# Dilated attention: values in residue order, copied by transfers inside SBUF in place of a second projection

## The chip, the core and the metric

The kernel runs on one core of a Trainium2 chip. The metric is the device time of one execution in microseconds (us), and lower is better. The engines named here are PE (TensorE matmul), PEld (TensorE weight load, which overlaps PE), DVE (VectorE), ACT (ScalarE), POOL (GpSimd) and SP (SyncE, which in this kernel issues nearly all transfers). A "q" behind an engine's name, as in SPq, is its sequencer, where DMA issues and waits appear.

## What is computed

The program runs four layers, each an attention-like part and a feed-forward part, over 2 x 1024 tokens of width 128. Only the attention of the last layer is changed. Cut to what matters, with sequence length S = 1024, 16 heads of width 64 and B = 2 sequences:

```python
q, k, v = x @ w_q, x @ w_k, x @ w_v            # 128 -> 16 heads of 64, f32
local   = same segment of 64 tokens
dilated = (diff > 0) & (diff % 4 == 0) & (diff <= 256)
scores  = q @ k^T / 8, masked to local | dilated
out     = softmax(scores) @ v ; then @ w_o
```

A token's place modulo 4 is its residue. A far key counts for a query only if both have the same residue.

## The kernel before

`dilated_attention` handles two heads at a time: 8 head pairs, 2 sequences b, so 16 passes, numbered n = 2 * pair + b. A pass has 8 query tiles of 128 tokens (KT = 8), and the code for one query tile is called a slot here, i = 0 to 7. The engines run their own written-out order of slots, tied together by semaphores that count up over the whole stage. Tokens in a tile are sorted by residue in advance (`xr`, 4 groups of 32 rows).

In slot i of pass n, PE does in this order: the scores of tile i (L1667 for the tile's own 128 keys, L1673 for the far keys, by residue); the transposes of the probabilities of tile i-1, first head (`turn`, L1686); the product of the probabilities of tile i-2 with the values (`weigh`, L1696 for the own keys, and for every fourth tile L1704 for the far keys of four tiles together); a part of the projections of pass n+1 (`project`, L1650 and L1657); and the transposes of tile i-1, second head. DVE finds the row maximum (L1826), negates it (L1829), inverts the sum (L1835), divides (L1842) and copies the turned own block out of PSUM (L1847). ACT takes the exponential (L1757) and copies the turned far blocks (`farT`, L1765).

The projections of a pass are a list `PROJ`, two 512-token halves of each kind. Kinds q and k are one matmul each (L1650). Kind v makes the values of eight tiles in residue-sorted tile order, V[b] (L1657, weights from `xr`). Kind r makes the same values a second time in the order that the far product wants, VR[b]: partition = one quarter of tiles by 32 tokens, for each half and residue. Its matmuls (L1657, too) read as weights every fourth column of `g.xnT`. `IN_SLOT` says in which slot which entry is done:

```python
PROJ = [(which, c) for which in "qkvr" for c in range(2)]
IN_SLOT = [[0], [1], [2], [3], [4, 5], [], [6], [7]]
```

ACT copies q and v out of PSUM (L1747, L1750), DVE copies k and r (L1818, L1820). The semaphore `copied` counts these copies, `projected` counts the projections. The scores of a pass's tile 0 wait until all projections of the pass are copied. VR is read by L1704 only, in slot 5 (tiles 0 to 3) of the pass and in slot 1 of the next pass (tiles 4 to 7).

The weights of a head pair, one tile `w` of 192 KB with a single buffer, are loaded by SP (L1637) when all projections of the pair before are done. That is in slot 7 of pass 2 * pair. They are first needed by projection 0 in slot 0 of pass 2 * pair + 1, which already works for the next pair. There are 7 such loads beside the first.

Of the kernel before, what the change touches and what calls it, by code (L numbers as in the profile page):

```python
# [24 lines left out]
P = 128  # L25
D = 128
B = 2
T = 1024
NT = B * T
TILES = NT // P  # L30
CH = 512
# [373 lines left out]
KT = T // P  # L405
# [1144 lines left out]
PAIRS = 8  # L1550
HEAD3 = 64
SEGMENT = 64
STRIDE = 4
REACH = STRIDE * SEGMENT
RES = P // STRIDE
# [14 lines left out]
def dilated_attention(nc, g, W, outT):  # L1570
# [5 lines left out]
    s = open_scope(nc, g)  # L1576
    ps = g.ps
# [3 lines left out]
    with s.ctx:  # L1581
        w = s.sb("w3", [P, 3, P])
        mask = s.sb("mask3", [P, KT, WIDE])
        xr = s.sb("xnT_by_residue", [P, NT])
        Q = [s.sb(f"Q3_{b}", [P, T]) for b in range(B)]
        K = [s.sb(f"K3_{b}", [P, T]) for b in range(B)]
        V = [s.sb(f"V3_{b}", [P, KT, P]) for b in range(B)]
        VR = [s.sb(f"VR3_{b}", [P, 2, STRIDE, P]) for b in range(B)]
# [9 lines left out]
        wloaded = s.sem("da_weights")  # L1598
        cleared = s.sem("da_cleared")
        permuted = s.sem("da_permuted")  # L1600
        projected = s.sem("da_projected")
        copied = s.sem("da_copied")
        sc = s.sem("da_scores")
        mxd = s.sem("da_max")
        maxd = s.sem("da_masked")
# [6 lines left out]
        av = s.sem("da_weighed")  # L1612
# [11 lines left out]
                return n, b, i - k  # L1624
            return None if isinstance(n, int) and n == 0 else (n - 1, 1 - b, i - k + KT)

        PROJ = [(which, c) for which in "qkvr" for c in range(2)]
        NPROJ = len(PROJ)
        IN_SLOT = [[0], [1], [2], [3], [4, 5], [], [6], [7]]

        @block.sync
        def _(sp):
            sp.dma_start(w[:], W["wqkv"][0]).then_inc(wloaded, 16)
            sp.dma_start(mask[:], W["mask"]).then_inc(const, 16)
            with sp.Fori(0, PAIRS - 1) as hp:
                sp.wait_ge(projected, hp * 2 * NPROJ + 2 * NPROJ)
                sp.dma_start(w[:], W["wqkv"][bass.ds(hp + 1, 1)].rearrange("a p s n -> (a p) s n")).then_inc(wloaded, 16)  # L1637
            sp.wait_ge(wloaded, 16 * PAIRS)
            sp.wait_ge(const, 16)

        @block.tensor
        def _(pe):
            def project(n, b, j, bank):

                which, c = PROJ[j]
                if j == 0:
                    pe.wait_ge(wloaded, (n // B) * 16 + 16)
                if which in "qk":
                    a = b * T + c * CH
                    mm = nc.tensor.matmul(ps[:, bank, :], w[:, "qk".index(which), :], xr[:, a:a + CH], start=True, stop=True)  # L1650
                else:
                    for k in range(4):
                        if which == "v":
                            rows = xr[:, b * T + (4 * c + k) * P:b * T + (4 * c + k + 1) * P]
                        else:
                            rows = g.xnT[:, b * T + c * CH + k:b * T + (c + 1) * CH:STRIDE]
                        mm = nc.tensor.matmul(ps[:, bank, k * P:(k + 1) * P], rows, w[:, 2, :], start=True, stop=True)  # L1657
                mm.then_inc(projected, 1)

            def scores(n, b, qt):  # L1660
                u = 2 * qt
                if qt == 0:
                    pe.wait_ge(copied, n * NPROJ + NPROJ)
                at_least(pe, maxd, n * UN + u)
                rows = [slice(HEAD3 * h, HEAD3 * (h + 1)) for h in range(2)]
                for h in range(2):
                    nc.tensor.matmul(ps[:, h, 0:P], Q[b][rows[h], qt * P:(qt + 1) * P], K[b][rows[h], qt * P:(qt + 1) * P],  # L1667
                                     start=True, stop=True)
                c0, c1 = halves(qt)[0], halves(qt)[-1] + 1
                by_residue = K[b][:, c0 * CH:c1 * CH].rearrange("p (t r m) -> p r t m", r=STRIDE, m=RES)  # L1670
                for r in range(STRIDE):
                    for h in range(2):
                        mm = nc.tensor.matmul(ps[RES * r:RES * (r + 1), h, P:P * (1 + c1 - c0)],  # L1673
                                              Q[b][rows[h], qt * P + RES * r:qt * P + RES * (r + 1)], by_residue[rows[h], r],
                                              start=True, stop=True)
                        if r == STRIDE - 1:
                            mm.then_inc(sc, 1)

            def turn(n, b, qt, h):
                u = 2 * qt + h  # L1680
                pe.wait_ge(divd, n * UN + (u + 1))
                at_least(pe, ev_dve, n * UN + u)
                at_least(pe, ev_act, n * UN + u)
                for k in range(width(qt) // P):
                    bank, at = (TB, 0) if k == 0 else (TB + 1, k - 1)
                    mm = nc.tensor.transpose(ps[:, bank, at * P:(at + 1) * P], probs[qt % 2][h][:, k * P:(k + 1) * P], g.ident[:])  # L1686
                mm.then_inc(tr, 1)

            def weigh(n, b, qt):
                pe.wait_ge(ev_dve, n * UN + (2 * qt + 2))  # L1690
                pe.wait_ge(ev_act, n * UN + (2 * qt + 2))
                half = qt // HALF
                if qt % HALF == 0:
                    at_least(pe, oc, n * 2)
                for h in range(2):
                    mm = nc.tensor.matmul(ps[HEAD3 * h:HEAD3 * (h + 1), OB + half, qt % HALF * P:(qt % HALF + 1) * P],  # L1696
                                          V[b][:, qt, HEAD3 * h:HEAD3 * (h + 1)], ownT[qt % 2][h][:],
                                          start=(qt % HALF == 0), stop=False)
                if qt % HALF == HALF - 1:
                    for r in range(STRIDE):  # L1700
                        for c in range(2):
                            for h in range(2):
                                dst = ps[HEAD3 * h:HEAD3 * (h + 1), OB + half, :].rearrange("p (t r m) -> p r t m", r=STRIDE, m=RES)[:, r]
                                mm = nc.tensor.matmul(dst, VR[b][:, c, r, HEAD3 * h:HEAD3 * (h + 1)],  # L1704
                                                      farT[h][:, c, r, half * HALF:(half + 1) * HALF, :],
                                                      start=False, stop=(r == STRIDE - 1 and c == 1))
                mm.then_inc(av, 1)

            def slot(n, b, i, more):
                last, older = before(n, b, i, 1), before(n, b, i, 2)  # L1710
                scores(n, b, i)
                if last:
                    turn(*last, 0)
                if older:
                    weigh(*older)
                if more:
                    for j in IN_SLOT[i]:
                        pe.wait_ge(copied, (n + 1) * NPROJ + max(j - 1, 0))
                        project(n + 1, 1 - b, j, PB + j % 2)
                if last:  # L1720
                    turn(*last, 1)

            pe.wait_ge(permuted, 1)
            for j in range(NPROJ):
                project(0, 0, j, j)
            for i in range(2):
                slot(0, 0, i, True)
            with pe.Fori(0, PAIRS - 1) as hp:
                for i in range(2, B * KT + 2):
                    slot(hp * B + i // KT, i // KT % B, i % KT, True)  # L1730
            for i in range(2, B * KT):
                slot((PAIRS - 1) * B + i // KT, i // KT, i % KT, i < KT)
            end = B * PAIRS - 1
            turn(end, 1, KT - 1, 0)
            weigh(end, 1, KT - 2)
            turn(end, 1, KT - 1, 1)
            weigh(end, 1, KT - 1)

        @block.scalar
# [71 lines left out]
        def _(dve):  # L1811
            def copy_projected(n, b, j, bank):

                which, c = PROJ[j]
                dve.wait_ge(projected, n * NPROJ + (j + 1))
                dve.wait_ge(copied, n * NPROJ + j)
                if which == "k":
                    nc.vector.tensor_copy(K[b][:, c * CH:(c + 1) * CH], ps[:, bank, :]).then_inc(copied, 1)  # L1818
                else:
                    nc.vector.tensor_copy(VR[b][:, c], ps[:, bank, :].rearrange("p (r d) -> p r d", d=P)).then_inc(copied, 1)  # L1820

            def largest(n, b, qt, h):

# [25 lines left out]
            def slot(n, b, i, more):  # L1849
# [14 lines left out]
                if last:  # L1864
                    copy_turned(*last, 1)
                for j in IN_SLOT[i] if more else []:
                    if PROJ[j][0] in "kr":
                        copy_projected(n + 1, 1 - b, j, PB + j % 2)

            dve.wait_ge(const, 16)  # L1870
            nc.vector.tensor_copy(xr[:].rearrange("p (t r m) -> p t r m", r=STRIDE, m=RES),
                                  g.xnT[:].rearrange("p (t m r) -> p t r m", r=STRIDE, m=RES)).then_inc(permuted, 1)
            for j in range(NPROJ):
                if PROJ[j][0] in "kr":
                    copy_projected(0, 0, j, j)
            for i in range(2):
                slot(0, 0, i, True)
# [254 lines left out]
```

## Time and profile before

| | before |
|---|---|
| median of 3 runs | 2193.54 us (2188.48 to 2199.94) |
| profiled execution: its time | 2195.26 us |
| profiled execution: its span | 2193.5 us |
| mean granted TensorE clock | 0.928 |
| PE busy / DVE busy / ACT busy over the span | 1712.5 / 1347.1 / 860.4 us |
| stage of the dilated attention | about 1535 to 2065 us |
| packets of the transfers on SP's queue | 39280, 59.11 MB |

A busy PE is a modelled figure: matmuls are pipelined and consecutive ones overlap in the records. The span is the profiled execution from its first to its last instruction. The granted clock is a share of TensorE's full 2.4 GHz.

### The profile page before, as it was taken

How to read it: one execution, taken by the hardware profiler on the slowest of the kernel's cores; microseconds unless marked ns; L12 is line 12 of the kernel's file. 1: busy time of each engine (PE TensorE's matmuls, PEld its weight loads, DVE VectorE, ACT ScalarE, POOL GpSimd, SP SyncE). 2: the span in 40 equal slices, each digit the busy share in tenths (PEclk: the TensorE clock that was granted, in tenths of full speed). 3: DMA queues.
4: the chain of work that ended last, by engine and by line, in shares of the span. 5: the costliest groups of instructions: out<-in, count | busy, mean ns of one | idle time of the engine just before them, and what ended most of it. 6: DMA issues, size and time to landing. Idle time of an engine off the chain costs nothing. (4 is left out here: it accounts for less than half of the span.)

```text
span 2193.5 us, 32208 instructions
## 1 busy us (share of the span) xinstructions
PE 1712.5 (78%) x9537; PEld 862.4 (39%) x9594; DVE 1347.1 (61%) x3208; ACT 860.4 (39%) x1911; POOL 424.6 (19%) x296
## 2 busy tenths in 40 slices
PE   3888778658656665366666999996999999999797
PEld 2333333323612222122222444443566566666443
DVE  3666666732289998366776454455667667767433
ACT  1233323211333232267777222221455555555322
POOL 0555544430066663200000000000000000000000
PEclk9999999969889898579999899998999999999799
DMA  3000000020622120311110200000000000000100
GB/s 125 1 0 0 0 0 0 0 73 5 213 89 73 68 67 10 81 26 18 25 29 4 103 0 0 0 0 33 5 5 0 4 4 4 4 4 1 35 0 19
DMA packets 40357, 61.86 MB, mean 28 GB/s; under 512 B 7920, under 2 KB 21840, under 8 KB 40080
## 3 DMA queue, kind: packets, MB, share of 16 engines
q1 hardware_dynamic: 39280, 59.11, 9.2%
q0 software_dynamic: 1024, 2.10, 0.3%
q8 instruction: 26, 0.43, 0.1%
q14 instruction: 27, 0.22, 0.0%
HBM read 53.72 MB, written 7.47 MB: 28 GB/s over the span
## 5 line engine op out<-in xcount | busy, mean ns | idle before, releaser
L987 DVE TENSOR_TENSOR gu<-act_g,ps 128x512 f32<-128x512 f32 x184 | 126.3, 686 | 266.5 <-PE ps L950 189.7
L968 ACT ACTIVATE act_g<-ps 128x512 f32<-128x512 f32 x216 | 129.0, 597 | 353.7 <-PE ps L946 353.5
L937 PE MATMUL ps<-hid,wd 128*128 128x512 f32 x432 | 228.0, 610 | 9.9 <-DVE hid L989 8.9
L946 PE MATMUL ps<-xnT,wg 128*128 x432 | 230.3, 616 | 6.2 <-PEq L722 5.4
L691 DVE TENSOR_REDUCE negmax<-ps 128x1 f32<-128x1024 f32 (+7 forms) x256 | 184.3, 747 | 74.0 <-PE ps L602 29.5
L1757 ACT ACTIVATE probs<-masked,negmax 128x256 f32<-128x256 f32 (+1 forms) x256 | 143.9, 562 | 192.9 <-DVE negmax L1829 192.9
L653 ACT ACTIVATE probs<-ps,negmax 128x1024 f32<-128x1024 f32 (+7 forms) x256 | 187.1, 739 | 69.8 <-DVE negmax L691 69.8
L948 PE MATMUL ps<-xnT,wu 128*128 x368 | 194.5, 611 | 0.0
L1265 POOL TENSOR_TENSOR drive<-du,b_spread 128x1024 f32<-128x1024 f32 x64 | 150.3, 2353 | 186.6 <-DMA b_spread<-b_rows 107.2
L1211 PE MATMUL ps<-read,ident 128*128 128x512 f32 x256 | 135.3, 656 | 58.8 <-DVE read L1291 58.8
L602 PE MATMUL ps<-Q,K 128*128 128x512 bf16 (+3 forms) x360 | 98.9, 341 | 74.3 <-ACT probs L653 73.0
L1287 DVE TENSOR_TENSOR_SCAN state<-ps,drive 128x1024 f32<-128x1024 f32 x64 | 146.6, 2290 | 16.2 <-ACT ps L1249 9.1
L1686 PE MATMUL ps<-ident,probs 128*128 128x128 f32 x640 | 123.7, 292 | 13.4 <-ACT farT L1765 10.1
L1249 ACT ACTIVATE ps<-delta,A 128x1024 f32<-128x1024 f32 x64 | 71.6, 1118 | 151.3 <-DVE state L1287 151.2
L989 DVE TENSOR_TENSOR hid<-gu,ps 128x512 f32<-128x512 f32 x184 | 126.3, 687 | 6.4
L1826 DVE CUSTOM_DVE_ANT_0 masked<-ps,mask 128x256 f32<-128x256 f32 (+1 forms) x256 | 122.0, 477 | 1.0 <-PE ps L1673 1.0
L946 PEld LDWEIGHTS ps<-xnT,wg 128*128 128x128 f32 x432 | 82.4, 197 | 96.8 <-issue 91.0
L1847 DVE COPY ownT<-ps 128x128 f32<-128x128 f32 x256 | 73.4, 287 | 74.5 <-PE ps L1686 74.4
L1686 PEld LDWEIGHTS ps<-ident,probs 128*128 128x128 f32 x640 | 74.3, 149 | 102.5 <-issue 55.6
L768 POOL MEMSET combT<- 128x2048 bf16 x3 | 5.4, 1804 | 559.8 <-POOLq L1581 538.3
L937 PEld LDWEIGHTS ps<-hid,wd 128*128 128x128 f32 x432 | 83.2, 195 | 76.6 <-issue 57.8
L602 PEld LDWEIGHTS ps<-Q,K 128*128 128x128 bf16 x384 | 36.3, 99 | 193.7 <-ACT probs L653 150.1
(245 smaller groups left out, 2940.0 us busy)
## 6 DMA issues: line engine op xcount, KB each, us to landing
b_spread<-b_rows SPq DMA_DIRECT2D x32, 512.0 KB, 3.6
w<-in_L_w SPq DMA_DIRECT2D x32, 256.0 KB, 4.1
wg<-in_L_wg SPq DMA_DIRECT2D x13, 256.0 KB, 4.7
wd<-in_L_wd SPq DMA_DIRECT2D x13, 256.0 KB, 4.8
qk_parts<-parts SPq DMA_DIRECT2D x8, 384.0 KB, 2.8
Q<-qk_parts SPq DMA_DIRECT2D x48, 64.0 KB
K<-qk_parts SPq DMA_DIRECT2D x48, 64.0 KB
wu<-in_L_wu SPq DMA_DIRECT2D x11, 256.0 KB, 5.7
```

What stands on the lines that cost most here:

```text
L602: mm = nc.tensor.matmul(ps[:, bank + half, a % CH:CH], K[e][:, h, jt * P:(jt + 1) * P], Q[e][:, h, a:b], start=True, stop=not diag)
L653: nc.scalar.activation(probs[:, u % PR, jt * P:T], src, ACT.Exp, bias=negmax[:, u % PR:u % PR + 1], accum_out=total[:, u % PR:u % PR + 1]) ...
L691: nc.vector.tensor_reduce(negmax[:, u % PR:u % PR + 1], src, AX.X, ALU.max, negate=True).then_inc(mx, 1)
L937: nc.tensor.matmul(ps[:, OB, :], wd[:, f, :], hid[:, f % 2, :], start=(f == 0), stop=(f == FT - 1)).then_inc(down, 1)
L946: nc.tensor.matmul(ps[:, GB + f % 2, :], wg[:, f, :], g.xnT[:, where], start=True, stop=True).then_inc(up, 1)
L948: nc.tensor.matmul(ps[:, UB + f % 2, :], wu[:, f, :], g.xnT[:, where], start=True, stop=True)
L968: nc.scalar.activation(act_g[:, f % 2, :], ps[:, GB + f % 2, :], ACT.Silu).then_inc(silud, 1)
L1211: mm = nc.tensor.matmul(ps[:, Y + 2 * k + half, :], g.ident[:], read[:, e, k, half * CH:(half + 1) * CH], start=False, stop=False, skip_gr ...
L1265: nc.gpsimd.tensor_tensor(drive[:, e % 2, k, :], t.du[:, k, b * T:(b + 1) * T], bsp[:, e, :], ALU.mult).then_inc(drived, 1)
L1287: nc.vector.tensor_tensor_scan(state[:, k, :], wide(DB), drive[:, e, k, :], 0.0, ALU.mult, ALU.add).then_inc(scand, 1)
L1686: mm = nc.tensor.transpose(ps[:, bank, at * P:(at + 1) * P], probs[qt % 2][h][:, k * P:(k + 1) * P], g.ident[:])
L1757: nc.scalar.activation(probs[qt % 2][h][:, 0:m], masked[h][:, 0:m], ACT.Exp, bias=negmax[:, u:u + 1], accum_out=total[:, u:u + 1]).then_in ...
```

## The change

The kind r is taken out of the list of projections, with its matmuls on PE and its copies on DVE. In its place SP copies V[b] into VR[b] after the values of a pass have been copied out of PSUM: 16 transfers for each pass, one for each pair of a residue r and a quarter t. A transfer reads 32 partitions of V and writes 32 partitions of VR, with two pieces of 128 floats (512 bytes) in each, 32 KB in all. SP's loop over head pairs is written out. The load of the next pair's `w` stands behind the 32 transfers of the pair's two passes in SP's program. PE gets a wait on `regrouped[b]` in front of each group of L1704. The second half of v moves from slot 4 to slot 6.

```diff
+        regrouped = [s.sem(f"da_values_regrouped{b}") for b in range(B)]
+        MOVES = 16 * STRIDE * STRIDE
...
-        PROJ = [(which, c) for which in "qkvr" for c in range(2)]
+        PROJ = [(which, c) for which in "qkv" for c in range(2)]
         NPROJ = len(PROJ)
-        IN_SLOT = [[0], [1], [2], [3], [4, 5], [], [6], [7]]
+        IN_SLOT = [[0], [1], [2], [3], [4], [], [5], []]

         @block.sync
         def _(sp):
+            def regroup(n, b):
+
+                sp.wait_ge(copied, n * NPROJ + NPROJ)
+                if not isinstance(n, int) or n >= 2:
+                    sp.wait_ge(av, n * KT - KT)
+                for r in range(STRIDE):
+                    for t in range(STRIDE):
+                        sp.dma_start(VR[b][RES * t:RES * (t + 1), :, r, :],
+                                     V[b][RES * r:RES * (r + 1), t:KT:STRIDE, :]).then_inc(regrouped[b], 16)
+
             sp.dma_start(w[:], W["wqkv"][0]).then_inc(wloaded, 16)
             sp.dma_start(mask[:], W["mask"]).then_inc(const, 16)
-            with sp.Fori(0, PAIRS - 1) as hp:
-                sp.wait_ge(projected, hp * 2 * NPROJ + 2 * NPROJ)
-                sp.dma_start(w[:], W["wqkv"][bass.ds(hp + 1, 1)].rearrange("a p s n -> (a p) s n")).then_inc(wloaded, 16)
+            for hp in range(PAIRS):
+                for b in range(B):
+                    regroup(hp * B + b, b)
+                if hp < PAIRS - 1:
+                    sp.wait_ge(projected, hp * 2 * NPROJ + 2 * NPROJ)
+                    sp.dma_start(w[:], W["wqkv"][hp + 1]).then_inc(wloaded, 16)
             sp.wait_ge(wloaded, 16 * PAIRS)
+            for b in range(B):
+                sp.wait_ge(regrouped[b], MOVES * PAIRS)
...
                     for k in range(4):
-                        if which == "v":
-                            rows = xr[:, b * T + (4 * c + k) * P:b * T + (4 * c + k + 1) * P]
-                        else:
-                            rows = g.xnT[:, b * T + c * CH + k:b * T + (c + 1) * CH:STRIDE]
+                        rows = xr[:, b * T + (4 * c + k) * P:b * T + (4 * c + k + 1) * P]
...
                 if qt % HALF == HALF - 1:
+                    pe.wait_ge(regrouped[b], (n // B) * MOVES + MOVES)
                     for r in range(STRIDE):
...
-                if which == "k":
-                    nc.vector.tensor_copy(K[b][:, c * CH:(c + 1) * CH], ps[:, bank, :]).then_inc(copied, 1)
-                else:
-                    nc.vector.tensor_copy(VR[b][:, c], ps[:, bank, :].rearrange("p (r d) -> p r d", d=P)).then_inc(copied, 1)
+                nc.vector.tensor_copy(K[b][:, c * CH:(c + 1) * CH], ps[:, bank, :]).then_inc(copied, 1)
```

## Rows read from the trace of the kernel before

**Rows 1.** Stretch: length; busy PE, PEld, DVE, ACT, POOL; granted clock; DMA share, GB/s.
```profile
1600.00:1700.00 100.00, 95.40 (x1027) 63.05 (x1025) 69.33 (x309) 53.98 (x168) 0.00 (x0) 0.98 0.01 2
```

**Rows 2.** Groups by line and shape, stage alone: busy us, mean ns, idle before.
```profile
L1657 PE MATMUL ps<-w,xnT 128*128 128x128 f32 x256 | 67.9, 409 | 0.0
...
L1657 PE MATMUL ps<-w,xnT_by_residue 128*128 128x128 f32 x256 | 32.7, 281 | 0.0
...
L1820 DVE COPY VR<-ps 128x512 f32<-128x512 f32 x32 | 21.8, 681 | 4.1 <-PE ps L1657 4.1
```

**Rows 3.** Timeline of PE, pass 6: start, length, line, tiles, count, idle before.
```profile
1737.72 0.49 PE L1667 MATMUL ps<-K,Q 64*128 64x128 f32 x4 [1.06 <-DVE VR L1820]
...
1739.26 1.13 PE L1650 MATMUL ps<-xnT_by_residue,w 128*128 128x512 f32 x2
...
1748.90 0.49 PE L1667 MATMUL ps<-K,Q 64*128 64x128 f32 x4
...
1752.48 0.49 PE L1667 MATMUL ps<-K,Q 64*128 64x128 f32 x4
...
1756.65 0.49 PE L1667 MATMUL ps<-K,Q 64*128 64x128 f32 x4
...
1760.74 0.49 PE L1667 MATMUL ps<-K,Q 64*128 64x128 f32 x4
...
1764.78 0.49 PE L1667 MATMUL ps<-K,Q 64*128 64x128 f32 x4
...
1769.73 0.63 PE L1667 MATMUL ps<-K,Q 64*128 64x128 f32 x4 [1.06 <-DVE VR L1820]
```

**Rows 4.** Timeline of PE, pass 15, the last: slots without any projection.
```profile
2051.94 0.49 PE L1667 MATMUL ps<-K,Q 64*128 64x128 f32 x4
...
2054.62 0.52 PE L1686 MATMUL ps<-ident,probs 128*128 128x128 f32 x3 [0.96 <-ACT farT L1765]
2055.07 0.49 PE L1667 MATMUL ps<-K,Q 64*128 64x128 f32 x4
...
2057.64 0.41 PE L1686 MATMUL ps<-ident,probs 128*128 128x128 f32 x2 [0.96 <-ACT farT L1765]
```

**Rows 5.** Timeline of all engines, start of the stage.
```profile
1540.59 0.58 ACT L1750 COPY V<-ps 128x512 f32<-128x512 f32 x1 [0.31 <-PE ps L1657]
...
1545.06 0.49 PE L1667 MATMUL ps<-K,Q 64*128 64x128 f32 x4 [0.78 <-DVE VR L1820]
```

**Rows 6.** Timeline of ACT, pass 6, slot 4: both halves of v copied.
```profile
1757.03 1.27 ACT L1750 COPY V<-ps 128x512 f32<-128x512 f32 x2
```

**Rows 7.** Timeline of SP's queue: issues of transfers, several stretches.
```profile
40.52 0.42 SPq L265 DMA_DIRECT2D wup<-in_L_wup  x1
40.99 0.42 SPq L265 DMA_DIRECT2D wdown<-in_L_wdown  x1
...
465.14 8.84 SPq L1047 DMA_DIRECT2D dispatch<-zero_rows  x16
...
923.60 2.02 SPq L414 DMA_DIRECT2D Q<-qk_parts  x6
...
1768.62 0.33 SPq L1637 DMA_DIRECT2D w<-in_L_wqkv  x1
```

**Rows 8.** DMA issues by line: count, KB of each, median us to landing.
```profile
w<-in_L_wqkv SPq DMA_DIRECT2D x8, 192.0 KB, 2.3
...
dispatch<-zero_rows SPq DMA_DIRECT2D x16, 64.0 KB, 1.9
```

**Rows 9.** Weight loads by line, stage alone: idle time before them, last column.
```profile
L1704 PEld LDWEIGHTS ps<-farT,VR 128*64 128x64 f32 x1024 | 59.6, 142 | 0.0
...
L1696 PEld LDWEIGHTS ps<-ownT,V 128*64 128x64 f32 x512 | 26.2, 139 | 23.1 <-issue 22.4 <-DVE ownT L1847 0.7
```

**Rows 10.** Stretches, columns as in rows 1.
```profile
1704.60:1708.70 4.10, 4.05 (x29) 1.90 (x30) 2.04 (x11) 1.35 (x5) 0.00 (x0) 0.58 0.16 46
1737.70:1740.70 3.00, 2.98 (x30) 1.38 (x30) 1.91 (x11) 0.99 (x4) 0.00 (x0) 1.00 0.00 0
...
2037.00:2058.00 21.00, 15.46 (x212) 9.26 (x210) 15.27 (x72) 11.50 (x37) 0.00 (x0) 1.00 0.01 2
```

More of the change, by code:

```diff
@@ L1866, in slot @@
                 for j in IN_SLOT[i] if more else []:
-                    if PROJ[j][0] in "kr":
+                    if PROJ[j][0] == "k":
                         copy_projected(n + 1, 1 - b, j, PB + j % 2)
@@ L1873, in _ @@
             for j in range(NPROJ):
-                if PROJ[j][0] in "kr":
+                if PROJ[j][0] == "k":
                     copy_projected(0, 0, j, j)
```

## The prediction

> **What bounds the kernel now.** I read first the page's slices, to find the stage, and then the busy time of a stretch inside it: PE is busy for 95.4 of 100 us at a granted clock of 0.98, DVE for 69 and ACT for 54 [rows 1]. That looks like a stage bound by PE, from which 1 us of matmul less is 1 us less. The timeline says it more exactly, so I went through it slot by slot. A slot runs from the first L1667 of one tile to that of the next. In pass 6, slot 3 takes 3.58 us with half a K projection in it, slot 4 takes 4.17 with both halves of v, slots 6 and 7 take 4.04 and 4.95 with half of r each [rows 3]. The last pass projects nothing, and its slots show what is left: 3.13 us for slot 6, in which PE stands idle for 0.96 us until ACT has copied farT [rows 4]. So there are two limits. One is PE's own work. The other is a loop through the engines: scores on PE, row maximum on DVE, exponential and farT copy on ACT, the second transposes on PE, next scores. A projection lies in the loop's gap on PE and costs nothing as long as it fits. Of PE work taken out, only what sticks out of the gap comes back.
>
> **What is removed.** The r matmuls keep PE busy for 67.9 us, 2.12 us a half (32 halves), against 1.02 us for a half of v [rows 2]. The reader is to see that this is the upper bound and not the gain. By slot, for the 15 passes that project inside the slots:
>
> - Slot 4 keeps one half of v, 1.02 us, which is less than the half K projection (1.13 us long in a row of its shape) with which slot 3 takes 3.58. So 4.17 falls to 3.58: 0.59 a pass, 8.9 us.
> - Slot 6 changes 2.12 us of r for 1.02 us of v. The loop's floor is 3.13 with a gap of 0.96, so I take 3.20: 0.84 a pass, 12.6 us.
> - Slot 7 projects nothing any more. Its 4.95 us also hold the wait for the last VR copy, 1.06 us of idle PE before the scores [rows 3], since `copied` is then complete long before. The floor from the last pass is 2.57 us up to its second transposes and 0.41 for these [rows 4], 2.98 together: 1.97 a pass, 29.6 us.
> - At the start of the stage the two halves of r are on the path. The last v copy ends at 1541.17, and the first scores start at 1545.06 behind the VR copy [rows 5]. With 0.1 us for the signal, 3.8 us.
>
> The sum is 54.9 us. DVE loses 21.8 us of copies [rows 2]; beyond the wait just counted I give nothing for them, since DVE idles in the stage.
>
> **What is added on SP.** The 16 transfers of a pass can go when ACT has copied the second half of v. In slot 4 of pass 6 two such copies run from 1757.03 for 1.27 us, the slot having begun at 1756.65 [rows 3, 6]; so one copy ends about 1.02 us after the next slot's first scores. With v in slot 6, SP starts about 1.1 us into slot 7. Issues then follow one another. No transfer inside SBUF is in this trace. The nearest rows are: six with 8 partitions each in 2.02 us, 0.35 us apart; `wup`, 32 partitions as here, 0.47 us before the next; and the 16 of `zero_rows` in 8.84 us, 0.56 apart [rows 7]. I take 0.47, for the number of partitions is the same: 16 x 0.47 = 7.5 us.
>
> For VR itself that is early enough. The last transfer goes out 8.6 us into slot 7 and lands 1.9 later, by `zero_rows` [rows 8], at 10.5. VR is wanted in slot 5 of the next pass: 2.98 us for slot 7, 18.9 - 0.6 for slots 0 to 4 [rows 3], and some 1.5 of slot 5, 22.8 in all. Each issue could take 1.2 us before PE waited there.
>
> The load of `w` is another matter. Now it is issued in slot 7 of the even pass as soon as r is projected (at 1768.62, 3.84 us after the slot began [rows 3, 7]), with nothing ahead of it, and lands 2.3 us later [rows 8]. After the change it stands behind the 16 transfers of the odd pass, which wait in the same slot 7. Counted from the start of slot 7: 1.1 + 7.5 + 2.3 = 10.9 us until `w` has landed. It is wanted by the projection of slot 0, 1.54 us into that slot (1739.26 against 1737.72 [rows 3]), at 2.98 + 1.54 = 4.5 us. PE waits 6.4 us, and behind this wait are queued the projection, the second transposes and the next scores, so DVE and ACT run dry too. Seven loads make 7 x 6.4 = 44.8 us. By the neighbours' ends (0.35 and 0.56 us an issue) it is 4.5 and 7.9 us late, 31 and 55 us.
>
> The Trainium skill, DMA: Bandwidth & Descriptors, section "Rules for kernel authors", speaks against this change: many small transfers should be joined into one, since below 64 KB one pays mostly overhead. Its section "Anatomy of one DMA" gives about 2.0 us of fixed cost a transfer; an estimate with that paid 16 times in a row would be 32 us of moves a pass, and `w` 31 us late. The 16 `zero_rows` transfers went out 0.56 us apart though each took 1.9 to land [rows 7, 8], so the trace does not bear out a fixed cost paid in a row.
>
> **Smaller terms.** PE waits before each group of L1704, 32 times. Weight loads behind a wait show 22.4 us of idle time put down to issue, for 128 groups, 0.18 each, where L1704 now shows none [rows 9]. Slots 1 and 5 are full of PE work, so this is 0 to 5.6 us; I take 3. After the pause of 1.06 us the clock was 0.58 in the first slot of pass 5, against 1.00 in pass 6, and the slot was about 1.1 us longer [rows 10]. A pause of 6.4 us will bring the 1.2 GHz level too, and perhaps for a second slot: 0 to 7.7 us for 7 pauses, less what the vanished pauses give back; I take 3. Without projections the clock stayed at 1.00 for 21 us [rows 10], so I see no general loss of clock.
>
> **The sum.** -54.9 + 44.8 + 3 + 3 = -4.1 us. The profiled span of 2193.5 becomes 2189.4, and its time of 2195.26 about 2191.2; that time lies 1.7 us above the median of 2193.54, and on the median's footing the forecast is 2189 us, 0.2% less. A change below 0.5%, 11 us, can't be told from none here.
>
> **The rivals.**
>
> 1. The forecast: the late `w` takes most of the gain back. Within 0.5% of before. Chance 0.46.
> 2. The moves leave SP quickly. At 0.35 us an issue the sum is -54.9 + 31.3 + 6 = -17.6, 2176 us. If `w` were not late at all, it would be -54.9 + 3, 2142 us; for this the 16 issues would have to fit into about 1.1 us, which no row supports. Faster by over 0.5% begins where the delay is below 5.4 us, an issue of 0.41 us. Chance 0.27.
> 3. The transfers of `w` also queue behind the data of the moves, or the issues stall. At 0.56 us an issue and 1.9 us of further landing `w` is 9.8 us late, and the sum is -54.9 + 68.6 + 6 = +20, 2213 us. It decides from 8.6 us of delay, 2.2 more than I forecast. Against it: `zero_rows` moved twice the bytes per transfer at this pace and landed in 1.9 [rows 8]. Chance 0.24.
> 4. The moves are served one after another, 1.9 us each: 30.4 us for 16. `w` comes 29 us late, 7 x 29 = 205 us, and the other passes wait for VR by about 9 us each, 9 x 9 = 81. The time is about 2420 us. Rows 7 speak against it. Chance 0.03.
>
> **How the numbers follow.** Faster by over 0.5% has rival 2's 0.27; the same has 0.46; slower has 0.27 from rivals 3 and 4. The range leaves out the far ends of rivals 2 and 3 and all of 4: from 2174 (0.35 us an issue, small terms at their low end) to 2209 (between 0.56 us an issue alone, 2200, and the 2213 of rival 3). The likeliest case alone holds 2183 to 2204.
>
> **What would show it.** In the new trace the 16 issues of a pass should stand about 0.47 us apart in SP's queue, the load of `w` right behind them, and PE's longest wait should be the first L1650 of slot 0 in passes 1, 3, to 13, 7 times some 6 us, for the DMA of `w`. PE should not wait at L1704 for VR. Slots 4, 6 and 7 should be near 3.6, 3.2 and 3.0 us, and the first scores about 3.8 us earlier. Issues near 0.35 or 0.56 us apart, or a `w` that lands much more than 2.3 us after its issue, would make the sum wrong; so would a slot 7 that stays long for a reason which the last pass doesn't show.

## The result and the profile after

The changed kernel takes 2209.83 us (median of 7 runs, 2202.52 to 2217.84) against 2193.54 before (now 7 runs, with the same median and range as the 3): a ratio of 1.006, with an interval of 1.0036 to 1.0084. So it is slower by about 13 us by the ratio, and by 16.3 us between the medians. The forecast was 2189 us, no difference to be told; the measured time lies 1 us above the stated range. The two profiled spans, 2202.1 and 2193.5 us, differ by less, since in the profiled execution of the changed kernel the layers ahead of this stage ran 6.9 us shorter, and what follows its last scores 2.0 us.

Who waited for whom in the stage says where the time went. Columns: waiting engine, tile and line; what it waited for; us in total, times, the longest.

```profile
POOL combT L768 <- POOLq L1581: 556.5, 1, 556.5
ACT probs L1772 <- DVE negmax L1841: 174.2, 255, 1.8
DVE ownT L1859 <- PE ps L1700: 111.2, 40, 11.4
ACT farT L1780 <- PE ps L1700: 82.1, 23, 11.2
DVE inv L1847 <- PE ps L1687: 70.4, 118, 1.1
PEld ps L1667 <- DMA w<-in_L_wqkv: 68.4, 7, 10.6
PE ps L1667 <- DMA w<-in_L_wqkv: 66.7, 7, 10.4
```

PE's biggest wait in the stage is new: 66.7 us in 7 pieces for the load of `w`. L1667 is now the projection of q and k, L1681 and L1687 the scores of the own and the far keys, L1700 the transposes and L1719 the far product. The longer waits of DVE and ACT for L1700 are the same pauses seen from engines behind PE; the top row is POOL waiting for the next stage's work and costs nothing. The whole view has no wait for VR, and the wait for the VR copy at the scores [rows 3] is gone.

The timeline of PE, from the last slots of pass 2 into pass 3, to be held against pass 6 of before [rows 3]:

```profile
1616.11 0.49 PE L1681 MATMUL ps<-K,Q 64*128 64x128 f32 x4
...
1619.70 0.49 PE L1681 MATMUL ps<-K,Q 64*128 64x128 f32 x4
...
1623.78 0.49 PE L1681 MATMUL ps<-K,Q 64*128 64x128 f32 x4
...
1626.91 0.49 PE L1681 MATMUL ps<-K,Q 64*128 64x128 f32 x4
...
1629.83 0.49 PE L1681 MATMUL ps<-K,Q 64*128 64x128 f32 x4
...
1640.74 2.08 PE L1667 MATMUL ps<-xnT_by_residue,w 128*128 128x512 f32 x2 [9.30 <-DMA w<-in_L_wqkv]
1642.61 0.63 PE L1700 MATMUL ps<-ident,probs 128*128 128x128 f32 x2
1643.17 0.80 PE L1681 MATMUL ps<-K,Q 64*128 64x128 f32 x4
```

Slot 4 takes 3.59 us (1616.11 to 1619.70), slot 6 takes 3.13 and slot 7 takes 2.92, where before they took 4.17, 4.04 and 4.95. Then slot 0 of the odd pass takes 13.34 us (1629.83 to 1643.17), with a hole of 9.30 us in it.

The stage as a whole goes by three rows of the changed kernel, its first projection and its first and last scores of own keys, and by the first projection of before:

```profile
1525.45 6.22 PE L1667 MATMUL ps<-xnT_by_residue,w 128*128 128x512 f32 x8 [10.28 <-DVE xnT_by_residue L1883]
...
1534.14 0.49 PE L1681 MATMUL ps<-K,Q 64*128 64x128 f32 x4 [0.68 <-ACT V L1765]
...
2065.64 0.49 PE L1681 MATMUL ps<-K,Q 64*128 64x128 f32 x4
```

```profile
1532.36 6.41 PE L1650 MATMUL ps<-xnT_by_residue,w 128*128 128x512 f32 x8 [10.25 <-DVE xnT_by_residue L1871]
```

From the first to the last scores that is 531.5 us, against 510.0 before (1545.06 to 2055.07 [rows 4, 5]).

The reason stands in SP's queue: ACT's copy of the second half of v, and then SP's issues in the same stretch.

```profile
1627.29 0.59 ACT L1765 COPY V<-ps 128x512 f32<-128x512 f32 x1
...
1627.91 10.19 SPq L1642 DMA_DIRECT2D VR<-V  x16
...
1638.15 0.58 SPq L1652 DMA_DIRECT2D w<-in_L_wqkv  x1
```

SP begins 1.00 us into slot 7, and the 16 issues keep it busy until 1638.10. The load of `w` follows, 11.24 us after the start of slot 7; before, it came at 3.84. One issue of a move takes 0.60 us, with the gap to the next 0.64 (1627.91 to 1638.15, 16 times); the transfers themselves are short:

```profile
L1642 SPq DMA_DIRECT2D VR<-V x256: 585/597/1735, 1534.1 to 2048.3; - x128
...
DMA to landing us min/median/max: 1.8/1.9/3.1
```

The first row has the least, median and longest issue in ns, the second the time until a move has landed. The same for the load of `w` behind the moves:

```profile
L1652 SPq DMA_DIRECT2D w<-in_L_wqkv x7: 583/585/593, 1569.4 to 1980.3; - x7
...
DMA to landing us min/median/max: 2.5/2.6/2.8
```

Last, the clock around the pause, by stretch (columns as in rows 1): pass 2, the slots behind the pause, and the pause.

```profile
1606.00:1621.00 15.00, 14.32 (x159) 8.03 (x155) 10.99 (x48) 8.78 (x27) 0.00 (x0) 1.00 0.08 20
1640.00:1648.00 8.00, 7.26 (x63) 4.69 (x63) 2.34 (x12) 2.12 (x7) 0.00 (x0) 0.59 0.03 10
...
1632.00:1640.00 8.00, 0.00 (x0) 0.00 (x0) 0.87 (x5) 0.94 (x5) 0.00 (x0) 0.56 0.24 60
```

PE does nothing from 1632 to 1640, and the 8 us behind it show a granted clock of 0.59, so mostly the 1.2 GHz level. That stretches a half of the Q projection from 1.13 [rows 3] to 2.08 us.

### The profile page after: what moved, and what is told of

Its sections match the earlier page's. It is cut to its first block and busy times, and to the rows that moved or that the text cites. A ratio compares the mean times of both kernels' runs of the same rounds, so it can differ in the third digit from the quotient of the medians.

```text
span 2202.1 us, 31860 instructions
## 1 busy us (share of the span) xinstructions
PE 1658.9 (75%) x9281; PEld 805.7 (37%) x9338; DVE 1326.7 (60%) x3176; ACT 854.0 (39%) x1911; POOL 424.6 (19%) x296
## 5 line engine op out<-in xcount | busy, mean ns | idle before, releaser
L1700 PE MATMUL ps<-ident,probs 128*128 128x128 f32 x640 | 126.4, 297 | 30.1 <-ACT farT L1780 26.0
L1667 PE MATMUL ps<-xnT_by_residue,w 128*128 128x512 f32 x128 | 80.3, 717 | 77.0 <-DMA w<-in_L_wqkv 66.7
L1700 PEld LDWEIGHTS ps<-ident,probs 128*128 128x128 f32 x640 | 69.0, 144 | 126.9 <-DVE probs L1854 63.5
```

## The experiments

The theory: `w` is late only because SP issues 16 transfers of the odd pass ahead of it, at a price for each issue, and the change without this would bring the gain that the slots show. The rivals: the data of the moves holds `w` up on the DMA engines; the moves cost the other engines something; or the removed projection gives less than I counted.

**w first.** The load goes ahead of the odd pass's moves.

```diff
             for hp in range(PAIRS):
-                for b in range(B):
-                    regroup(hp * B + b, b)
+                regroup(hp * B, 0)
                 if hp < PAIRS - 1:
                     sp.wait_ge(projected, hp * 2 * NPROJ + 2 * NPROJ)
                     sp.dma_start(w[:], W["wqkv"][hp + 1]).then_inc(wloaded, 16)
+                regroup(hp * B + 1, 1)
```

> SP's loop issues the load of w before the 16 transfers of the odd pass, all else as in the changed kernel. Theory (w is late only because SP issues 16 transfers of 0.64 us ahead of it): the 7 waits of 9.5 us at the first L1667 of slot 0 vanish, and with them the two slots at the low clock behind each; slot 0 falls from 13.3 to about 3.0 us and slot 1 from 6.1 to 4.6, 11.8 us seven times, 83 us in all: 2120 to 2140 us, faster than both kernels. Rival A (the moves' data delays whatever else is on the 16 DMA engines): w is now ahead of the data, so the time falls as well; the run on ACT's queue tells the two apart. Rival B (what the removed projection gave back was less than the 55 us I counted, the loop through DVE and ACT being longer): 2150 us or more.

Measured: 2127.82 us, a ratio to the kernel before of 0.9704 (0.968 to 0.9729). It beats both kernels. SP's queue around an odd pass, the 32 being the moves of passes 3 and 4, and the beginnings of PE's slots 7, 0 and 1 there, with the projection in slot 0:

```profile
1609.80 0.34 SPq L1651 DMA_DIRECT2D w<-in_L_wqkv  x1
1611.08 38.40 SPq L1642 DMA_DIRECT2D VR<-V  x32
```

```profile
1610.09 0.49 PE L1681 MATMUL ps<-K,Q 64*128 64x128 f32 x4
...
1613.00 0.49 PE L1681 MATMUL ps<-K,Q 64*128 64x128 f32 x4
...
1614.54 1.12 PE L1667 MATMUL ps<-xnT_by_residue,w 128*128 128x512 f32 x2
...
1615.99 0.49 PE L1681 MATMUL ps<-K,Q 64*128 64x128 f32 x4
```

`w` is issued at 1609.80, before slot 7 begins at 1610.09, and slot 0 is 2.99 us long with no wait in it. Every pass from 1 to 14 now takes 28.2 to 28.5 us. The time is the theory's, and the third rival falls; the first rival would give the same time here, since `w` now goes ahead of the data as well.

**w on ACT's queue.** The moves stay where they are; the load stands behind the copy of v in ACT's program.

```diff
-                if hp < PAIRS - 1:
-                    sp.wait_ge(projected, hp * 2 * NPROJ + 2 * NPROJ)
-                    sp.dma_start(w[:], W["wqkv"][hp + 1]).then_inc(wloaded, 16)
...
+                if i == 6 and b == 0 and more and not isinstance(n, int):
+                    act.dma_start(w[:], W["wqkv"][bass.ds(n // B + 1, 1)].rearrange("a p s n -> (a p) s n")).then_inc(wloaded, 16)
```

> The moves stay on SP in their order; the load of w is issued by ACT instead, right behind its copy of the second half of v, so while the moves of the odd pass are being issued and moved. Theory (SP's issue time): as with w first, 2120 to 2145 us, w lands some 2.3 to 3 us after its issue. Rival A (the data of the moves holds w up on the DMA engines): w lands many us after its issue and PE still waits several us in slot 0, 2165 us or more.

Measured: 2127.13 us, ratio 0.9692 (0.967 to 0.9714). The issues of the load and its time to landing, then the first load beside the moves on SP's queue:

```profile
L1800 ACTq DMA_DIRECT2D w<-in_L_wqkv x7: 339/339/388, 1565.1 to 1905.3; - x7
...
DMA to landing us min/median/max: 2.2/2.3/2.4
```

```profile
1565.12 0.39 ACTq L1800 DMA_DIRECT2D w<-in_L_wqkv  x1
...
1565.72 4.42 SPq L1642 DMA_DIRECT2D VR<-V  x6
```

The load goes out as ACT's copy of v begins, 0.60 us ahead of the first move, in all 7 passes. So this run has `w` first once more, on another queue, and does not put the load behind the moves' data as was meant. What speaks against the first rival is the changed kernel itself: there the load goes out behind all 16 moves and lands 2.6 us after its issue, against 2.3 before [rows 8]. The data holds it up by 0.3 us at most, of a wait of 9.5; the rest is its later issue. By the Trainium skill, DMA: Bandwidth & Descriptors, section "Rules for kernel authors", spreading transfers over several issuing engines brings no bandwidth and saves only the sequencer's issue time. The time saved here is that of SP's 16 issues; no run here tests the bandwidth.

**No moves.** After passes 0 and 1 SP moves nothing. In the first of these two runs I left the moves of both passes ahead of the first load of `w`; the second run has that load ahead of the moves of pass 1.

```diff
-            for hp in range(PAIRS):
-                for b in range(B):
-                    regroup(hp * B + b, b)
+            for b in range(B):
+                regroup(b, b)
+            for hp in range(PAIRS - 1):
...
-                    pe.wait_ge(regrouped[b], (n // B) * MOVES + MOVES)
+                    pe.wait_ge(regrouped[b], MOVES)
```

> The moves are made for passes 0 and 1 only, later passes use the VR of these (so the far values are wrong from pass 2 on); the load of w has nothing ahead of it. This is the gain of the removed projection by itself. Theory: moves that are not in the way of w cost nothing, so this equals the run with w first within 0.5%, 2120 to 2140 us. Rival: the transfers slow PE, DVE or ACT through SBUF; then this is faster than the run with w first by over 0.5%.

> As the run without moves after passes 0 and 1 (the far values are wrong from pass 2 on), but with the first load of w ahead of the transfers of pass 1, which in that run held it up once. Theory (moves that don't stand ahead of w cost nothing): slot 0 of pass 1 falls from 13.9 to 3.0 us, and the time equals the run with w first, 2120 to 2135 us. Rival (the transfers cost the engines something that the run with w first still pays): under 2115 us.

Measured: 2140.05 us in the first, where PE waits once for `w`, 9.9 us in pass 1, and 2126.4 us in the second, ratio 0.9676 (0.9636 to 0.9716). The first missed its range, and the 0.5%, because of my own order of the first load. The second equals the run with `w` first, 0.9704 (0.968 to 0.9729), within the intervals, and from the first to the last scores of own keys both took 446.7 us in their traces. So 512 KB of moves a pass or none make no difference that can be told, if they don't stand ahead of `w`, and the second rival falls.

**The moves split.** Twice as many issues, the same bytes.

```diff
-                        sp.dma_start(VR[b][RES * t:RES * (t + 1), :, r, :],
-                                     V[b][RES * r:RES * (r + 1), t:KT:STRIDE, :]).then_inc(regrouped[b], 16)
+                        for c in range(2):
+                            sp.dma_start(VR[b][RES * t:RES * (t + 1), c, r, :],
+                                         V[b][RES * r:RES * (r + 1), t + STRIDE * c, :]).then_inc(regrouped[b], 16)
```

> Each move is split into its two pieces of 512 bytes a partition, so 32 issues a pass and the same bytes, in the changed kernel's order. Theory (a price per issue on SP, about 0.6 us whatever the bytes): w is 10.2 us later, 7 times, +72 us, and VR, due about 22.8 us after the start of slot 7 and landed after 23.5, starts to be waited for: 2275 to 2310 us. Rival (a price per descriptor or byte): each issue takes half the time, and the total stays within 15 us of the changed kernel's 2210.

Measured: 2285.63 us, ratio 1.0432 (1.0397 to 1.0468).

```profile
PE ps L1668 <- DMA w<-in_L_wqkv: 134.8, 7, 19.3
...
PE ps L1720 <- DMA VR<-V: 5.3, 3, 4.4
```

L1668 is the projection and L1720 the far product in this run. PE waits 19.3 us for each `w` in place of 9.5, 9.7 more for 16 more issues: 0.61 us an issue, for half the bytes in each. VR is now late too, three times; most of that is in pass 0.

**Eight ahead of w.** Half of the odd pass's moves ahead of the load, half behind it.

```diff
-                for b in range(B):
-                    regroup(hp * B + b, b)
+                regroup(hp * B, 0)
+                regroup(hp * B + 1, 1, range(0, 2))
                 if hp < PAIRS - 1:
...
+                regroup(hp * B + 1, 1, range(2, 4))
```

> Of the odd pass's 16 transfers eight go ahead of the load of w and eight behind it; nothing else changes. Theory (w late by 0.64 us for each issue ahead of it): w lands 5.1 us earlier than in the changed kernel, PE's wait falls from 9.4 to about 4.3 us a load, and the time lies midway between the changed kernel and the run with w first, 2165 to 2180 us, still below the kernel before. Rival (the delay does not go by the number of issues, but by the odd pass's moves being there at all): nearer to one of the two ends, below 2150 or above 2195 us.

Measured: 2171.4 us, ratio 0.9912 (0.9881 to 0.9943), as expected.

```profile
PE ps L1668 <- DMA w<-in_L_wqkv: 29.9, 7, 5.0
```

That is 4.3 us a load. With 8, 16 and 32 issues ahead the wait is 4.3, 9.5 and 19.3 us: it goes by the count of issues, 0.61 to 0.66 us each. Half the bytes an issue at the same price also speaks against issues that stall on the data.

**What sets the price of an issue.** In the remaining runs the 16 transfers of passes 2 to 15 are replaced, in the same place of SP's program, by others of 32 or 64 KB each. Each cut shows the new transfer; the two runs with a spare tile also have SP wait for its moves into the same half of it, two passes before.

```diff
+                        if n < 2:
                             sp.dma_start(VR[b][RES * t:RES * (t + 1), :, r, :],
                                          V[b][RES * r:RES * (r + 1), t:KT:STRIDE, :]).then_inc(regrouped[b], 16)
+                        else:
+                            sp.dma_start(VR[b][RES * t:RES * (t + 1), :, r, :],
+                                         W["wqkv"][n // B][RES * r:RES * (r + 1), 0:3:2, :]).then_inc(regrouped[b], 16)
```

> From pass 2 on the 16 transfers have the same destination, partitions and pieces, but read the projection weights from HBM instead of V (so the far values are wrong). Theory (it is the SBUF source that makes an issue cost 0.64 us rather than the 0.47 of the small HBM loads that I had taken as the nearest): issues 0.47 us apart, w 2.7 us earlier and about 19 us less than the changed kernel. Rival (the shape, 32 partitions with two pieces, makes it 0.64): no change in the spacing, 2205 to 2220 us.

```diff
...
+                            sp.dma_start(spill[n, r, t], V[b][RES * r:RES * (r + 1), t:KT:STRIDE, :]).then_inc(regrouped[b], 16)
```

> From pass 2 on the 16 transfers read V as before but write to HBM instead of VR (so the far values are wrong). With the run that reads from HBM this says which side sets the price of an issue. Theory (SBUF as source): 0.56 to 0.64 us apart. Rival (SBUF on both sides at once): 0.47 us.

```diff
...
+                            sp.dma_start(spare[:, b, k, :], V[b][:, k % KT, :]).then_inc(regrouped[b], 16)
```

> From pass 2 on the 16 transfers copy V tiles to a spare tile in SBUF over all 128 partitions, one piece of 512 bytes each, 64 KB a transfer instead of 32 (VR is not written, so the far values are wrong). Theory (a price for every issue from SBUF to SBUF, whatever its partitions and bytes): issues 0.6 to 0.65 us apart, PE waits for w 9 to 10 us in slot 0, about 2210 us. Rival (32 partitions, a quarter of the tile, make it dear): 0.47 us, PE waits 6 to 7 us, about 2190.

```diff
...
+                            sp.dma_start(spill[n, k], V[b][:, k % KT, :]).then_inc(regrouped[b], 16)
```

> From pass 2 on the 16 transfers copy one V tile each (128 partitions, one 512-byte piece of the 4 KB row) to a contiguous 64 KB in HBM, 2-dimensional as the zero_rows transfers of the kernel before, whose issues were mostly 0.47 us apart (VR is not written, so the far values are wrong). Theory (any transfer out of SBUF costs SP about 0.64 us in a burst): 0.6 to 0.65 us apart, as from SBUF to SBUF. Rival (writing to SBUF, or more than two dimensions, makes it dear): 0.47 us.

```diff
...
+                            sp.dma_start(spill[n, k], g.ident[:]).then_inc(regrouped[b], 16)
```

> The same with the identity tile as source, a tile of exactly 512 bytes a partition like zero_rows. If V's being a part of a larger tile makes the issue dear: 0.47 us apart here and 0.64 with V. If neither is dear, the destination in SBUF is what counts; if both are, zero_rows was cheap for another reason, which stays open.

```diff
...
+                            sp.dma_start(spare[:, b, k, :], g.ident[:]).then_inc(regrouped[b], 16)
```

> The identity tile copied 16 times into a spare tile in SBUF (VR is not written from pass 2 on). Against the same source to HBM this tells whether the destination in SBUF has a price: 0.64 us apart if the transfer inside SBUF is what is dear, 0.47 if only a piece of a larger source tile is.

Measured: the median of one issue, the time, and the stage from its first to its last scores of own keys. The first two times are medians of 7 and 4 runs, the others are of one run each; the kernel before took 2193.16 and 2195.79 us beside them. The stage is the surer comparison, for the layers around it move a time too: the first projection began anywhere from 1522 to 1541 us in the traces.

| transfer | partitions, pieces | issue, ns | time, us | stage, us |
|---|---|---|---|---|
| none (the kernel before) | | | 2193.54 | 510.0 |
| V to VR (the change) | 32, two | 597 | 2209.83 | 531.5 |
| V to VR, split (32 a pass) | 32, one | 591 | 2285.63 | 607.6 |
| V to spare tile | 128, one | 601 | 2206.39 | 526.0 |
| identity to spare tile | 128, one | 601 | 2207.26 | 530.9 |
| weights in HBM to VR | 32, two | 427 | 2200.58 | 509.6 |
| V to HBM | 128, one | 432 | 2197.09 | 509.9 |
| identity to HBM | 128, one | 432 | 2193.68 | 510.0 |
| V to HBM | 32, two | 595 | 2213.36 | 528.0 |

The issues of the run that reads HBM, those ahead of one load of `w` and the load, PE's waits for `w` in all (the projection is L1671 there), and the wait for this load, in pass 3:

```profile
L1646 SPq DMA_DIRECT2D VR<-in_L_wqkv x224: 311/427/1503, 1613.6 to 2037.2; - x112
```

```profile
1641.84 7.36 SPq L1646 DMA_DIRECT2D VR<-in_L_wqkv  x16
...
1649.24 0.42 SPq L1656 DMA_DIRECT2D w<-in_L_wqkv  x1
```

```profile
PE ps L1671 <- DMA w<-in_L_wqkv: 47.3, 7, 9.8
```

```profile
1651.56 2.08 PE L1671 MATMUL ps<-xnT_by_residue,w 128*128 128x512 f32 x2 [6.19 <-DMA w<-in_L_wqkv]
```

All four kinds of transfer inside SBUF cost 0.59 to 0.60 us an issue, whatever the source tile, partitions and bytes. With HBM on one side three of four cost 0.43. The source in SBUF alone does not decide, as my theory for these runs had it: V to HBM in 128 rows is cheap. The fourth, 32 partitions with two pieces from SBUF to HBM, costs 0.595, and why stays open. With the HBM source PE waits 9.8 us in pass 1, where the moves are still those inside SBUF, and 6.25 us in the mean of the other six, where the prediction has 6.4.

## Why the prediction was wrong, step by step

- **Two limits, and only what sticks out of the loop comes back: right.** Slots 4, 6 and 7 fell to 3.59, 3.13 and 2.91 us against 3.58, 3.20 and 2.98. The 15 passes gain 53.1 us (0.59, 0.91 and 2.04 a pass). At the start of the stage the stretch from the first projection to the first scores went from 12.7 to 8.7 us, 4.0 against 3.8. In all 57.1 us where I had 54.9, of the 67.9 us of matmuls taken out.
- **VR itself early enough: right.** There is no wait for it in the changed kernel.
- **w late behind the moves: the mechanism was right, its size was not.** The term that failed is "16 x 0.47 = 7.5 us". I chose `wup`, a load from HBM, for its number of partitions. An issue inside SBUF costs 0.64 us with its gap, 10.2 us for 16. With the 2.6 us that `w` then took to land (2.3 before [rows 8]), PE waited 9.5 us a load and not 6.4: 66.7 us and not 44.8. My upper bound of 0.56 us, from `zero_rows`, was too low, since no row of the trace was a burst inside SBUF, and the bound had no allowance for that; it is also a mean, of issues with a median of 0.43 us and a longest of 1.39. The run that reads HBM has the price that I took: 16 issues and the gap to `w` in 7.4 us (1641.84 to 1649.24). Its stage is 0.5 us shorter than before, and with 3.9 us won ahead of it that makes -4.4 us, where -4.1 was forecast. So this one term carries the miss, though a match that close is luck in part, since smaller errors cancel. SP began 1.00 us into slot 7, against 1.02 (the 1756.65 that this was read from is the beginning of slot 5, not of slot 4).
- **Smaller terms.** The added PE waits cost nothing to be seen: slots 1 and 5 stayed at 4.56 and 4.08 us. The clock cost more than the 3 us that I gave it. In the 7 passes with a pause slots 0 and 1 are 13.57 and 5.89 us in the mean, against 2.99 and 4.56 with `w` first: 11.91 us a pass, 83.4 in all, of which 66.7 is the wait and 16.7 the low clock and what comes with it. On the other side the kernel before had longer slots 0 and 1 behind its own pauses, 1.3 to 1.4 us longer in passes 1, 3, 5, 7, 8 and 13 (the prediction read 1.1 from a stretch that ends before the slot does); where these are gone, and with 0.8 us in pass 15, it gives 9.0 us back. The net is 7.7 us.
- **The sum.** -53.1 - 4.0 + 83.4 - 9.0 = +17.3 us, against a forecast of -4.1. From the first to the last L1681 the stage took 531.5 us, against 510.0 for L1667 before: +21.5, and with the 4.0 us won ahead of it +17.5. The runs have +16.3 by the medians and about 13 by the ratio. Term by term, the wait for `w` cost 21.9 us more than forecast and the clock 4.7 more; PE's waits for VR cost 3 less, and the removed projection gave 2.2 more.
- **The rivals.** It came out near rival 3: 9.5 us late where slower by 0.5% was to begin at 8.6. Of that rival's two reasons, data that queues accounts for 0.3 us at most; the issues were slower than the rows I had taken. The Trainium skill's rule against many small transfers, named in the prediction, was right in direction: twice the issues for the same bytes cost 2285.63 us. The prediction's estimate of 2.0 us paid for each transfer in a row did not come true; the moves overlapped, each landing in 1.9 us while the next went out 0.64 after it. The section that it cites there, "Anatomy of one DMA", gives its 2.0 us for the path of transfers that GpSimd issues, which the prediction left out, and puts most of it down to completion.

## What to carry to other kernels

A transfer moved to another place of a queue must be costed as everything that is issued ahead of it, and in this kernel a burst of small transfers had a price for each issue, not for each byte (16, 32 and 64 KB inside SBUF at 0.59 to 0.60 us). Put the transfer that someone waits for soonest first: swapping two groups of issues took the changed kernel from 2209.83 to 2127.82 us, 3% under the kernel before. Where a kernel has a loop through several engines, read the floor of a slot from one that lacks the work you mean to take out; here it was right to 0.1 us.

## What the hardware showed that I had not expected

- An issue on SP's queue inside SBUF took 0.59 to 0.60 us in a burst, against 0.43 for most transfers with HBM on one side, and a load of `w` behind a burst of moves took 0.58 to issue in place of 0.33 [rows 7]. Behind moves of 0.43 us it took 0.43. What makes an issue inside SBUF slower is not shown.
- The clock dips of the kernel before, such as 0.58 in pass 5 [rows 10], followed a pause of only 1.06 us for the VR copy, and slot 0 then took 4.32 us (the first two rows below). But the same pause stands before passes 2, 4, 6, 9 to 12 and 14, whose slot 0 took 2.98 to 2.99 us, so the pause alone does not decide it, and what does is not shown. In the run with `w` first, without the pause for VR, the clock stayed at 1.00 over 440 us of the stage (the last row). PE was busy for less of it than before [rows 1], and still stood idle for 0.97 us in slot 7 of every pass and for 1.2 us in pass 15:

```profile
1704.65 0.49 PE L1667 MATMUL ps<-K,Q 64*128 64x128 f32 x4 [1.06 <-DVE VR L1820]
...
1708.97 0.49 PE L1667 MATMUL ps<-K,Q 64*128 64x128 f32 x4
```

```profile
1540.00:1980.00 440.00, 411.32 (x4962) 249.83 (x4954) 329.98 (x1529) 262.60 (x837) 0.00 (x0) 1.00 0.09 22
```
